# The two f16 parts of each x tile turned by one DMA transpose on the sync queue, in place of TensorE transposes and a ScalarE copy

## The edit

The TensorE transposes, the PSUM pair that held their result and the ScalarE copy go. The sync queue issues one DMA transpose a tile, from the cut pair (128 x 1024 f16) straight into the turned tile, after waiting for the low part and, from tile 2 on, for the products of two tiles before. The products, and the cuts that reuse the buffer, wait for the transpose to land. The last x loads, the loads of adj, the stores of flags and the two transposes of the first mask stand between these transposes, at fixed tiles.

```diff
--- before.py
+++ after.py
@@ -225,7 +225,8 @@
         x_summed, xs_ready, xmax_ready, xmax_reduced, y_scaled = sem("x_summed"), sem("xs_ready"), sem("xmax_ready"), sem("xmax_reduced"), sem("y_scaled")
         w_transposed = sem("w_transposed")
         xh_ready, xl_ready, xw_ready = sem("xh_ready"), sem("xl_ready"), sem("xw_ready")
-        x_transposed, xT_ready, y_done, z_done = sem("x_transposed"), sem("xT_ready"), sem("y_done"), sem("z_done")
+        y_done, z_done = sem("y_done"), sem("z_done")
+        x_turned = [sem(f"x_turned{u}") for u in range(2)]
         y32_ready, yh_ready, y_used = sem("y32_ready"), sem("yh_ready"), sem("y_used")
         z_ready, xi_ready, r_ready = sem("z_ready"), sem("xi_ready"), sem("r_ready")
         r_stored = [sem(f"r_stored{i}") for i in range(2)]
@@ -407,27 +408,41 @@
                 load_x(2)
                 load_x(3)
                 load_x(4)
-                sp.wait_ge(wl_ready, 2 * KB + 1)
-                sp.wait_ge(wa_ready, 2)
-                sp.wait_ge(w_squared, 3)
-                sp.wait_ge(wline_squared, 1)
-                for q in range(5, len(X_AT_ONCE) - 1):
-                    sp.wait_ge(x_landed[q - 2], 16)
-                    load_x(q)
-                sp.wait_ge(x_landed[q], 16)
-                load_adj(sp, 0, 0)
-                load_adj(sp, 0, 1)
-                for s in range(2):
-                    store_flags(sp, 0, s)
-                    load_adj(sp, 1, s)
-                for s in range(2):
-                    sp.wait_ge(w_ready, 2 + s + 1)
-                    load_adj(sp, 2, s)
-                for s in range(2):
-                    store_flags(sp, 1, s)
-                for s in range(2):
-                    turn_keep(sp, 0, s)
-
+
+                def turn_x(t):
+                    u = t % 2
+                    sp.wait_ge(xl_ready, t + 1)
+                    if t >= 2:
+                        sp.wait_ge(z_done, t - 1)
+                    sp.dma_start_transpose(xT[u].rearrange("p h (k i) -> p (h k) i", i=P),
+                                           x_cut[u].rearrange("p h d -> p (h d)")).then_inc(x_turned[u], 16)
+
+                for t in range(T):
+                    turn_x(t)
+                    if t == 1:
+                        sp.wait_ge(wl_ready, 2 * KB + 1)
+                        sp.wait_ge(wa_ready, 2)
+                        sp.wait_ge(w_squared, 3)
+                        sp.wait_ge(wline_squared, 1)
+                    if t >= 1 and t + 4 < len(X_AT_ONCE) - 1:
+                        sp.wait_ge(x_landed[t + 2], 16)
+                        load_x(t + 4)
+                    if t == 5:
+                        sp.wait_ge(x_landed[len(X_AT_ONCE) - 2], 16)
+                        load_adj(sp, 0, 0)
+                        load_adj(sp, 0, 1)
+                    if t == 11:
+                        store_flags(sp, 0, 0)
+                        load_adj(sp, 1, 0)
+                    if t == 13:
+                        store_flags(sp, 0, 1)
+                        load_adj(sp, 1, 1)
+                    if t == T - 3:
+                        turn_keep(sp, 0, 0)
+                        turn_keep(sp, 0, 1)
+                    if t >= T - 2:
+                        store_flags(sp, 1, t - T + 2)
+                        load_adj(sp, 2, t - T + 2)
             @block.gpsimd
             def _(pool):
                 nc.gpsimd.memset(ident[:, :], 0.0).then_inc(idents_ready, 1)
@@ -498,16 +513,8 @@
                         return
                     act.wait_ge(xs_ready, x_group(t) + 1)
                     if not early(t, 2):
-                        act.wait_ge(x_transposed, t - 1)
+                        act.wait_ge(x_turned[u], 8 * (t - u))
                     nc.scalar.activation(x_cut[u][:, 0, :].unsqueeze(1), x_slot(t), ACT.Copy, scale=xs[:, bass.ds(t, 1)]).then_inc(xh_ready, 1)
-
-                def copy_xT(t, u):
-                    if beyond(t, T):
-                        return
-                    act.wait_ge(x_transposed, t + 1)
-                    if not early(t, 2):
-                        act.wait_ge(z_done, t - 1)
-                    nc.scalar.activation(xT[u].rearrange("p h d -> p (h d)"), bank[4 + u][:, :].bitcast(F16), ACT.Copy).then_inc(xT_ready, 1)
 
                 def cut_y(t):
                     act.wait_ge(y_scaled, 1)
@@ -530,13 +537,11 @@
                 cut_x(0, 0)
                 cut_x(1, 1)
                 sums_x(2, 2)
-                copy_xT(0, 0)
                 nc.scalar.activation(watt[:, 0, :, 0:D], watt_in, ACT.Copy, scale=sc[:, S_W + 2:S_W + 3]).then_inc(wh_ready, 1)
                 nc.scalar.activation(watt[:, 0, :, D:D + 2], wa32[:], ACT.Copy, scale=sc[:, S_W + 3:S_W + 4]).then_inc(wh_ready, 1)
 
                 def step(t, u):
                     cut_x(t + 2, u)
-                    copy_xT(t + 1, 1 - u)
                     if early(t, 7):
                         sums_x(4 + 4 * t, 4)
                     if is_step(t, 7):
@@ -627,7 +632,7 @@
                         return
                     dve.wait_ge(xh_ready, t + 1)
                     if not early(t, 2):
-                        dve.wait_ge(x_transposed, t - 1)
+                        dve.wait_ge(x_turned[u], 8 * (t - u))
                     nc.vector.scalar_tensor_tensor(out=x_cut[u][:, 1, :].unsqueeze(1), in0=x_slot(t), scalar=xs[:, bass.ds(t, 1)],
                                                    in1=x_cut[u][:, 0, :].unsqueeze(1), op0=ALU.mult, op1=ALU.subtract).then_inc(xl_ready, 1)
 
@@ -701,22 +706,10 @@
                         last = nc.tensor.transpose(bank[n][:, c * P:(c + 1) * P], src[:, c, (n % KB) * P:(n % KB + 1) * P], ident[:, :])
                     last.then_inc(w_transposed, 1)
 
-                def transpose_x(t, u):
-                    if beyond(t, T):
-                        return
-                    pe.wait_ge(xl_ready, t + 1)
-                    if not early(t, 2):
-                        pe.wait_ge(xT_ready, t - 1)
-                    dst = bank[4 + u][:, :].bitcast(F16)
-                    for h in range(2):
-                        for k in range(KB):
-                            last = nc.tensor.transpose(dst[:, h * D + k * P:h * D + (k + 1) * P], x_cut[u][:, h, k * P:(k + 1) * P], ident16[:, :])
-                    last.then_inc(x_transposed, 1)
-
                 def products(t, u):
                     if beyond(t, T):
                         return
-                    pe.wait_ge(xT_ready, t + 1)
+                    pe.wait_ge(x_turned[u], 8 * (t - u) + 16)
                     if not early(t, 2):
                         pe.wait_ge(z_ready, t - 1)
                     for w, b, done in ((wnb_T, u, y_done), (wline_T, 2 + u, z_done)):
@@ -727,11 +720,9 @@
                         last.then_inc(done, 1)
 
                 def step(t, u):
-                    transpose_x(t + 1, 1 - u)
                     products(t, u)
 
                 pe.wait_ge(wl_ready, 2 * KB)
-                transpose_x(0, 0)
                 run_projection(pe, step)
```

## The program it belongs to

```python
# layer 0
Ab = A > 0
keep = Ab & (cumsum(Ab, axis=1) <= 64)
cnt = keep.sum(axis=1, keepdims=True)
nb_mean = (keep @ X) / maximum(cnt, 1.0)
xj = leaky_relu(nb_mean @ W_nb.T + b_nb)
xi = leaky_relu(X @ W_line.T + b_line)
x = layernorm(X + xi + where(cnt > 0, xj, 0))
# layer 1
Wh = x @ W + bW
e = leaky_relu((Wh @ a1 + b1)[:, None] + (Wh @ a2 + b2)[None, :], 0.2)
out = layernorm(x + softmax(where(adj > 0, e, -9e15), axis=1) @ Wh)
```

## Where the time went without the edit

| | |
|---|---|
| median of 3 runs | 1641.68 us (1639.73 to 1642.67) |
| profiled execution | 1642.84 us |
| its span | 1641.1 us |
| TensorE matmul busy | 1471.6 us (90%) |
| VectorE busy | 1205.9 us (73%) |
| ScalarE busy | 965.7 us (59%) |
| first product of the projection starts | 34.05 us |
| first matmul of the second block starts | 235.34 us |

### One profiled run, no edit

One profiled execution on the slowest core, in us unless ns is written; L12 is line 12 of the kernel. 1 busy time (PEld: TensorE's weight loads), 2 busy tenths in 40 slices (PEclk: granted clock), 3 DMA queues, 4 the chain that ended last, 5 costly groups with the idle time before them and its releaser, 6 DMA issues. The chain is left out here.

```text
span 1641.1 us, 28305 instructions
## 1 busy us (share of the span) xinstructions
PE 1471.6 (90%) x10528; PEld 886.0 (54%) x10528; DVE 1205.9 (73%) x1879; ACT 965.7 (59%) x1777; POOL 190.4 (12%) x156
## 2 busy tenths in 40 slices
PE   3989978889888988879898599999999999999996
PEld 2444433444444444444445367777766676767764
DVE  5777875556665666556645597989898989989882
ACT  5743533445544455344533466696877778686973
POOL 1101101222222222222220000000000000000000
PEclk9999989899999999999999799999999999999998
DMA  5531245767776787668851322132221323131101
GB/s 211 199 103 45 100 130 175 196 194 214 227 220 196 217 225 212 191 192 221 212 146 71 105 51 66 40 100 54 62 90 43 99 51 102 51 102 29 60 27 52
DMA packets 248086, 208.64 MB, mean 127 GB/s; under 512 B 208224, under 2 KB 208224, under 8 KB 239840
## 3 DMA queue, kind: packets, MB, share of 16 engines
q1 hardware_dynamic: 239984, 181.71, 39.7%
q0 software_dynamic: 8048, 26.22, 4.1%
HBM read 115.61 MB, written 41.94 MB: 96 GB/s over the span
## 5 line engine op out<-in xcount | busy, mean ns | idle before, releaser
L930 PE MATMUL psum<-reg_ab,reg_c 128*128 128x512 f16 x2048 | 465.9, 387 | 7.8 <-PEq L384 7.8
L1330 PE MATMUL psum<-reg_ab 128*128 128x385 f16 x1024 | 335.4, 328 | 19.6 <-ACT reg_ab L1077 14.2
L930 PEld LDWEIGHTS psum<-reg_ab,reg_c 128*128 128x128 f16 x2048 | 202.9, 100 | 245.9 <-issue 25.9
L1331 PE MATMUL psum<-reg_ab 128*128 128x384 f16 x1024 | 334.7, 327 | 0.0
L1332 PE MATMUL psum<-reg_ab 128*128 128x385 f16 x1024 | 334.7, 327 | 0.0
L1070 ACT ACTIVATE reg_ab<-reg_ab,reg_c 128x512 f32<-128x512 f32 x256 | 170.2, 712 | 132.7 <-DVE reg_ab L1198 132.5
L303 ACT ACTIVATE reg_c<-reg_c 128x512 uint8<-128x512 f16 x256 | 157.5, 618 | 145.4 <-DVE reg_c L292 145.4
L1344 PE MATMUL psum<-reg_ab 128*128 128x128 f16 x1024 | 178.5, 219 | 0.0
L1343 PE MATMUL psum<-reg_ab 128*128 128x128 f16 x1024 | 178.5, 219 | 0.0
L1345 PE MATMUL psum<-reg_ab 128*128 128x128 f16 x1024 | 178.3, 218 | 0.0
L725 PE MATMUL psum<-reg_ab 128*128 128x512 f16 x768 | 172.4, 381 | 0.3 <-ACT reg_ab L510 0.3
(11 more groups left out here) (164 smaller groups left out, 1805.7 us busy)
## 6 DMA issues: line engine op xcount, KB each, us to landing
reg_c<-in_adj SPq DMA_DIRECT2D x64, 1024.0 KB, 5.9
m_scratch<-reg_c SPq DMA_DIRECT2D x64, 256.0 KB, 6.6
reg_c<-m_scratch SPq DMA_DIRECT2D x32, 512.0 KB, 3.8
r_scratch<-reg_ab POOLq DMA_DIRECT2D x32, 256.0 KB, 2.3
r_in<-r_scratch SPq DMA_DIRECT2D x32, 256.0 KB, 2.6
hb_scratch<-xx POOLq DMA_DIRECT2D x32, 256.0 KB, 6.6
reg_c<-hb_scratch SPq DMA_DIRECT2D x8, 1024.0 KB, 5.6
reg_ab<-in_x SPq DMA_DIRECT2D x7, 1024.0 KB, 7.5
```

The costliest lines, as they stand in the source:

```text
L930: last = nc.tensor.matmul(bank[u][:, :], keepT[u][:, turned_at(j) * P:(turned_at(j) + 1) * P], y_parts[:, j, part, :], start=(j == 0 and p ...
L1330: nc.tensor.matmul(bank[k][:, 0:D + 1 - P], h, v_rows[:, j, P:D + 1], start=(g == 0 and jj == 0), stop=False, skip_group_check=True)
L1331: nc.tensor.matmul(bank[k][:, 0:D - P], h, v_low[:, j, P:D], start=False, stop=False, skip_group_check=True)
```

## On the chip

The edit cost 0.85% of the run time.

The changed kernel takes 1656.34 us (median of 41 runs, 1644.76 to 1678.54), the kernel before in the same comparison 1647.08 us (41 runs, 1623.04 to 1664.01). The ratio is 1.0085, with a 95% interval of 1.0065 to 1.0106: slower. It leaves out, as slow runs, those more than 1.5% above the fastest of their kernel, which are 20 of the 41 of before (its fastest is a lone 1623 us) and 2 of the changed kernel; over all runs the medians differ by 9.3 us, or 0.56%.

The account below looks back on a forecast made before the run. TensorE was taken to set the pace through most of the projection, VectorE near its end. The terms -13 + 6 + 2 - 1 gave -6 us, so 1636 us, with a range of 1625 to 1651 us.

Parts of the forecast that it names:

- the price of the waits on the sync queue in the projection: Projection: 6 us of waiting expected at the loads of x and 2 us behind two loads of adj.
- the second block taken as a fixed length: Second block: starts only when the first ends, so the projection's gain was to reach the kernel's end.
- TensorE sets the pace and 0.61 us of transposes a tile can go: Most of the projection: TensorE binds at 5.62 us a tile; the change takes 0.61 us of transposes off it.
- 13 us: Projection: gain over the 24 tiles or so where TensorE binds, at 0.55 us each.
- The DMA transpose lands in about 3 us and hides: Projection: estimated from mask transposes twice as large landing in 4.0 us; about 5.0 us is available to land.
- The feared case: Projection: transposes take 6 us, each of 24 tiles 0.4 us more; 1659 us; slower by over 0.2% given 0.26.
- 6 us of waiting at the loads of x: Projection's start: loads of x stand ahead of the transposes of tiles 2 and 3; 6 us lost.
- the sum: Whole kernel: -13 + 6 + 2 - 1 = -6 us, so 1636 us.
- 2 us behind the two loads of adj: Projection, after tile 5: transposes wait on the shared queue behind two loads of adj; 2 us lost.
- 1 us won near the end: Projection's end: VectorE is the limit; 1 us gained as products no longer stand behind the next tile's cut.
- What is gained here reaches the end: From projection to kernel end: the second block starts only when the first ends, so the gain carries through.

## Review

### Why the prediction was wrong

Forecast was 1636 us, 6 us faster, within 1625 to 1651 us; measured was a median of 1656 us, slower by 9.3 us than that of the kernel before in the same comparison, and a ratio of 1.0085. Two steps failed: the price of the waits on the sync queue in the projection, and the second block taken as a fixed length.

**Main cause of the outcome.** The transposes came late on the sync queue at the projection's start and end, which turned a gain into a loss of 4.4 us, and the second block, which the change does not touch, lost more of its races. The profiled executions, 14.6 us apart, differ by 4.4 us in the projection, by 10.9 us in the second block and by 0.7 us the other way behind it. In the second block GpSimd issues a gather and VectorE starts a pass of 2.29 us at nearly the same moment. If the gather begins first, its issue takes 0.99 us, at times up to 1.4 us; if it begins 0.05 us or more behind, it takes up to 3.2 us and the tile about 24 us instead of 19.3 us. The profile of before has six such tiles, that of the changed kernel nine. Over eight profiles that block took 612.5 us with two long tiles and 642.7 us with ten, 3.8 us for each. With a semaphore counted up by GpSimd behind the gather's issue, for which VectorE waits before its pass, the kernel before fell from 1646.1 to 1630.4 us and the changed one to 1628.7 us. The difference of the two was gone, and most of the scatter with it (7 us over six runs each, where the kernel before scattered over 32 us in eleven runs beside them). That even the projection's loss did not show in that pair is not explained.

**TensorE sets the pace and 0.61 us of transposes a tile can go: right, a little smaller.** A tile took 5.19 us instead of 5.62 us, 0.43 us less, where 0.55 us was counted. From tile 2 to 24 that brought about 9.3 us (the lag fell from 11.4 to 3.5 us, with 1.4 us lost on the way at tile 6), not 13 us.

**The DMA transpose lands in about 3 us and hides: right where TensorE sets the pace.** The median was 3.1 us. The feared case, transposes of 6 us in every tile, did not come.

**6 us of waiting at the loads of x: the stop was right, its price was not.** TensorE stood 6.22 us before tile 2. But from the first product after the stop to the end of that tile it took 8.1 us (54.62 to 62.76), where a tile at full clock takes 5.2 us: the granted clock is 0.66 over these products, so part of them ran at 1.2 GHz of 2.4. The Trainium skill, page "TensorE: Matmul & The Clock Gate", section "Part 1: The HAM clock gate (the "warmup" mystery)", has the clock as gated down when the engine has been idle; the trace agrees. Tile 2 lost 8.2 us in all. And the very first tile was left out of the sum: its transpose must land before anything runs, and its products start at 36.08 instead of 34.05 us and take 7.2 us instead of 6.0 us: 3.2 us late. The start thus cost 11.4 us where 6 us was counted. With the waits and the load moved behind the transpose of tile 2, and nothing else but the loads that follow, the second block started 9.2 us sooner and the kernel took 1645.8 us, ratio 0.9978 (0.9930 to 1.0026). So the idea of the change was sound in the projection, and the order on the queue was not.

**2 us behind the two loads of adj: right.** TensorE stood 1.72 us there, and tile 6 took 7.06 us instead of 5.63 us, 1.4 us more. **1 us won near the end: wrong, 0.9 us was lost.** The sum had no term for the two transposes of the first mask, which now stand on the same queue ahead of the transpose of tile 30, nor for the time that a transpose takes to land when VectorE's cut is late. TensorE stood 4.76 us before that tile, and the last 48 products of the projection took 13.1 us instead of 10.5 us, at a granted clock of 0.80 for 1.00.

Together: 11.4 - 9.3 + 1.4 + 0.9 = 4.4 us, where the sum had -6. The 10.4 us of error are 5.4 us at the start, 3.7 us in the gain of the tiles between and 1.9 us at the end, less 0.6 us behind the loads of adj.

**"What is gained here reaches the end": this step failed too.** The second block brought 10.9 us between the two profiles, and by the medians about 5 us (9.3 - 4.4, an estimate). It took the second block as a fixed length. It is not: its length hangs on which of two instructions starts first, 30 times over, and the 20.9 to 25 us tiles of the trace of before were there to be seen; the runs' scatter was not yet, with three runs within 3 us. Why the changed kernel loses more races is only in part known. The first pair of mask transposes of the second block took 4.6 to 5.0 us to issue in all five profiles of kernels that turn x by DMA, and 3.6 to 3.9 us in all three that do not. The flags are stored later for it, the gather of the second tile begins 18.8 to 20.0 us after the block's start against 18.0 to 18.1 us, and so loses its race in five of five against none of three. The lines of before and of the changed kernel, from their timelines (L772 and L763 are the load that starts the second block, L285 and L286 the mask transposes, L328 and L329 the gather, L292 and L293 VectorE's pass):

```profile
235.35 0.35 SPq L772 DMA_DIRECT2D r_in<-r_scratch  x1
...
240.98 3.61 SPq L285 DMA_TRANSPOSE reg_c<-reg_c  x2
...
253.33 1.42 POOL L328 DMA_INDIRECT reg_c<-m_scratch,reg_c  x1 [17.79 <-DMA m_scratch<-reg_c]
...
254.02 2.29 DVE L292 SCALAR_TENSOR_TENSOR reg_c<-reg_c 128x2048 f16<-128x2048 int32 x1
```

```profile
239.73 0.34 SPq L763 DMA_DIRECT2D r_in<-r_scratch  x1
...
245.34 4.80 SPq L286 DMA_TRANSPOSE reg_c<-reg_c  x2
...
258.42 2.29 DVE L293 SCALAR_TENSOR_TENSOR reg_c<-reg_c 128x2048 f16<-128x2048 int32 x1
258.90 2.66 POOL L329 DMA_INDIRECT reg_c<-m_scratch,reg_c  x1 [19.00 <-DMA m_scratch<-reg_c]
```

Where VectorE did not wait for a count behind the gather, the first eight tiles took 170 us in both profiles without the change and 171 to 177 us in the four with it, 4.4 us more in the mean. That is about what the medians leave for the second block; it is an estimate from six profiles. Why the issue is slower there was not found: putting the loads of adj and the stores of flags back to an earlier place left it at 5.0 us and the race lost. The races lost from 400 us on, one to six in each of these six profiles, scatter in both kernels, and how many of them the change adds on the average was not measured.

### What to carry to other kernels

When an operation moves from an engine to a queue, look at what stands ahead of it on that queue for its first two or three uses, where nothing is buffered yet: one load and one wait in the wrong place cost here as much as nineteen tiles gave back (8.2 us at 0.43 us each), and the stop is paid again in clock. Look at its last uses too, where other transfers share the queue. When a later stage shows tiles of two lengths, find what tips them before counting on any gain upstream to arrive. If GpSimd issues transfers beside a long VectorE pass, order the two by a semaphore counted up behind the issue, not ahead of it.

### What was not expected of the hardware

- The issue of a gather by GpSimd took 0.99 us, at times up to 1.4 us, and up to 3.2 us if a VectorE pass of 2.29 us with two SBUF inputs began 0.05 us or more ahead of it; it then ended 3.14 to 3.26 us after the pass began in all 55 cases, and the tile lost about 4.8 us, save at the block's end. The edge is between 0.04 and 0.05 us over the eight profiles.
- A count that stands ahead of the gather in GpSimd's stream reached VectorE 0.77 us before the gather began; one that stands behind it reached VectorE about when the gather began (places from 0.19 us ahead of its start to 0.5 us behind), not when its 0.99 us were over.
- A wait of VectorE for the count behind the gather made the kernel before 0.8% faster (ratio 0.9920, 0.9888 to 0.9952), though it adds work to no engine and removes none.
- A DMA transpose of 128 x 1024 f16 within SBUF took 3.1 us to land in the median, 6.1 us behind a load of 1 MB issued 0.5 us before it, and 8.4 us at the most.
